# Regrouped second layer, and a last chunk handled in two halves of its 512 columns, in a fused recommendation kernel

### What is the reference?

```python
e = jnp.stack([tbl_0[ids[:, 0]], ..., tbl_49[ids[:, 49]]], axis=1)   # 512 x 50 x 16
gram = jnp.einsum('bid,bjd->bij', e, e)
z = gram[:, I, J]                                                   # the 1225 pairs i < j
h = jnp.concatenate([z, dense_ctx], axis=1)                         # 1241 columns
h = jnp.maximum(h @ W_top1 + b_top1, 0.0)                           # 512
h = jnp.maximum(h @ W_top2 + b_top2, 0.0)                           # 256
y = h @ W_top3                                                      # 512 x 1
```

### What does the change do?

The second layer works on the groups [1], [2], [0, 3] and [4, 5, 6] of chunks (before: [0], [1], [2], [3, 4], [5, 6]); the last, of 128 samples, uses the transposed form. So there are three calls of `top2` and one of `top2_last`, where there were four and one. Chunks 0, 3, 4 and 5 are turned by a plain 128-wide transpose, and DVE adds the partial sums with a reduction ahead of the relu. The results of the first three groups are stored from their column by small DMAs instead of being turned into a row by PE. The last chunk's first layer is computed in two halves of 256 columns in two PSUM banks; each half is copied, turned, put through the relu and fed to the transposed layer by itself. The places of the pieces between the steps move.

```diff
-GROUPED = [[0], [1], [2], [3, 4], [5, 6]]
+GROUPED = [[1], [2], [0, 3], [4, 5, 6]]
+ENDS = len(GROUPED) - 1
+SLOTS = [0, 1, 2, 0]
...
-            sp.wait_ge(row_ready, len(GROUPED) - 1)
-            sp.dma_start(out.rearrange("b one -> one b"), yrow[:, :]).then_inc(stored, 16)
+            for i in range(ENDS):
+                sp.wait_ge(y_ready, i + 1)
+                for c in GROUPED[i]:
+                    n, at = samples(c), place_in(i, c)
+                    to = CHUNKS[c][0] * PER_STEP
+                    sp.dma_start(out[to:to + n, :], y[at:at + n, i:i + 1]).then_inc(stored, 16)
+            sp.wait_ge(row_ready, 1)
+            sp.dma_start(out[BATCH - ENDING:BATCH, :].rearrange("b one -> one b"), yrow[:, :]).then_inc(stored, 16)
...
+            def top1_last(half):
...
+                for k in range(K1 - 1):
+                    w = k % ways
+                    if k == ways:
+                        for v in range(ways):
...
+                            nc.tensor.matmul(half_of[half][n * v:n * (v + 1), own], z_of(c)[:, K1 - 1, :],
+                                             w1[:, K1 - 1, from_w1], start=False, stop=False)
+                    mm = nc.tensor.matmul(half_of[half][n * w:n * (w + 1), :], z_of(c)[:, k, :], w1[:, k, cols],
+                                          start=k < ways, stop=k + ways >= K1 - 1)
+                mm.then_inc(h1_ready, 1)
+
+            def turn_half(half):
...
+                pe.wait_ge(h1_copied, c + half + 1)
+                for m in range(half * MS // 2, (half + 1) * MS // 2):
+                    mm = nc.tensor.matmul(to_turn[half][:, m % (MS // 2), :], h1[:, m * P:(m + 1) * P],
+                                          const[:, C_JOIN:C_JOIN + PER_STEP], start=True, stop=True)
+                mm.then_inc(h1_turned, 1)
...
             def turn(c):
...
-                    if n in JOINS:
-                        mm = nc.tensor.matmul(h1tp[:, m, 0:n], block, const[:, JOINS[n]:JOINS[n] + n], start=True, stop=True)
-                    else:
-                        mm = nc.tensor.transpose(h1tp[:, m, :], block, const[:, C_ID:C_ID + P])
+                    mm = nc.tensor.transpose(h1tp[:, m, :], h1[:, m * P:(m + 1) * P], const[:, C_ID:C_ID + P])
...
             def top2_last():
...
-                pe.wait_ge(h1t_ready, len(CHUNKS))
-                for a in range(2):
-                    for m in range(MS):
-                        mm = nc.tensor.matmul(h2t_of[a], w2[:, m, a * P:(a + 1) * P], h1t[:, i % 2, m, 0:ENDING],
-                                              start=m == 0, stop=m == MS - 1)
-                    mm.then_inc(h2t_ready, 1)
+                for half in range(2):
+                    pe.wait_ge(h1t_ready, len(CHUNKS) + half)
+                    for a in range(2):
+                        for m in range(half * MS // 2, (half + 1) * MS // 2):
+                            mm = nc.tensor.matmul(h2t_of[a], w2[:, m, a * P:(a + 1) * P], h1t[:, SLOTS[i], m, 0:ENDING],
+                                                  start=m == 0, stop=m == MS - 1)
+                        if half:
+                            mm.then_inc(h2t_ready, 1)
...
             middle = {2: [(top1, 0, 0, 4)], 3: [(top1, 0, 4, 8)], 4: [(top1, 0, 8)], 6: [(top1, 1, 0, 3)], 7: [(top1, 1, 3, 6)],
-                      8: [(top1, 1, 7, 9)], 9: [(top2, 0)], 10: [(top1, 2, 4, 7)], 11: [(top2, 1)],
-                      12: [(top1, 3, 6, 10)], 13: [(turn, 3)], 14: [(top1, 4, 10)]}
-            after = {0: [(turn_step, 5)], 3: [(turn_step, 6)], 5: [(turn_step, 7), (turn, 0)], 7: [(top1, 1, 6, 7)],
-                     8: [(top1, 1, 9)], 9: [(turn, 1), (turn_y, 0), (top1, 2, 0, 4)], 10: [(top1, 2, 7)],
-                     11: [(turn, 2), (turn_y, 1), (top1, 3, 0, 6)], 12: [(top1, 3, 10), (top2, 2)],
-                     13: [(turn_y, 2), (top1, 4, 0, 10)], 14: [(turn, 4), (top1, 5, 0, 6)]}
+                      8: [(turn, 0), (top1, 1, 7, 9)], 9: [(top1, 1, 10)], 10: [(turn, 1), (top1, 2, 5, 7)], 11: [(top2, 0)],
+                      12: [(top1, 3, 8)], 13: [(top2, 2)], 14: [(top1, 4, 8)]}
+            after = {0: [(turn_step, 5)], 3: [(turn_step, 6)], 5: [(turn_step, 7)], 7: [(top1, 1, 6, 7)],
+                     8: [(top1, 1, 9, 10)], 9: [(top1, 2, 0, 5)], 10: [(top1, 2, 7)],
+                     11: [(turn, 2), (top1, 3, 0, 8)], 12: [(top2, 1), (turn, 3)], 13: [(top1, 4, 0, 8)], 14: [(turn, 4)]}
...
             turn_last(0)
-            top1(5, 6)
+            top1(5, 0, 6)
             multiply(LAST, 0)
             turn_last(1)
-            turn(5)
+            top1(5, 6)
             multiply(LAST, 1)
-            top1(6)
-            top2(3, 0, 2)
-            turn(6)
-            top2(3, 2)
+            turn(5)
+            top1_last(0)
+            top1_last(1)
+            turn_half(0)
+            turn_half(1)
             top2_last()
-            turn_y(3)
             row_of_last()
...
             def relu_h1(c):
...
-                nc.vector.tensor_scalar(h1t[:, i % 2, :, at:at + n], h1tp[:, :, 0:n], 0.0, None, ALU.max).then_inc(h1t_ready, 1)
+                src = h1tp[:, :, 0:n]
+                if n < P:
+                    parts = h1tp[:, :, :].rearrange("p m (w n) -> p m n w", n=n)
+                    src = h1s[:, :, 0:n]
+                    nc.vector.tensor_reduce(src, parts, AX.X, ALU.add).then_inc(h1_added, 1)
...
+                nc.vector.tensor_scalar(h1t[:, SLOTS[i], :, at:at + n], src, 0.0, None, ALU.max).then_inc(h1t_ready, 1)
```

More of the change, by code:

```diff
@@ L159 @@
 C_FOLD, C_MASK, C_Q, C_QB, C_H, C_QM, C_JOIN = [C_END + x for x in (0, 64, 72, 74, 76, 77, 77 + 2 * CHUNKS_OF)]
-JOINS = {32: C_JOIN, 64: C_JOIN + 32}
-C_ALL = C_JOIN + 96
+C_ALL = C_JOIN + QUAD
 def constants():
@@ L176, in constants @@
     c[:, C_H] = p // DIM
-    for n, at in JOINS.items():
-        c[p, at + p % n] = 1
+    c[p, C_JOIN + p % QUAD] = 1
     return c
@@ L226, in build @@
         h2t = sb("h2t", [P, 2, ENDING])
-        y = sb("y", [P, len(GROUPED)])
-        yrow = emb[0:1, :, :, :].rearrange("p k u x -> p (k u x)")[:, 0:BATCH]
+        y = sb("y", [P, ENDS])
+        yrow = emb[0:1, :, :, :].rearrange("p k u x -> p (k u x)")[:, 0:ENDING]
         flat_w1 = w1[:, :, :].rearrange("p k n -> p (k n)")
@@ L262, in build @@
         h1 = sb("h1", [P, H1])
-        h1t = sb("h1t", [P, 2, MS, P])
+        h1t = sb("h1t", [P, max(SLOTS) + 1, MS, P])
+        h1s = sb("h1s", [P, MS, P // 2])
         h2 = sb("h2", [P, H2])
@@ L273, in build @@
         pick = gram[:, :, :, :].rearrange("p a b n -> p (a b) n")
-        h1_of = [h2p] + [h1p] * (len(CHUNKS) - 2) + [gram[:, STEPS % 2, 0, :]]
-        h2t_of = [gram[:, STEPS % 2, 1, 0:ENDING], tr[:, 0:ENDING]]
+        h1_of = [h2p] + [h1p] * (len(CHUNKS) - 2)
+        h2t_of = [h1p[:, 0:ENDING], tr[:, 0:ENDING]]
+        half_of = [gram[:, STEPS % 2, half, 0:H1 // 2] for half in range(2)]
         sums = [h1p[:, :], h1tp[:, :, :].rearrange("p m b -> p (m b)"), h2p[:, :], h1p[:, :],
@@ L303, in build @@
         alone_gathered, alone_turned, alone_ready = sem("alone_gathered"), sem("alone_turned"), sem("alone_ready")
-        bd_low, bd_high, h1_half = sem("bd_low"), sem("bd_high"), sem("h1_half")
+        bd_low, bd_high, h1_added = [sem(n) for n in ("bd_low", "bd_high", "h1_added")]
         gram_half, gram_ready, z_a, z_b = [sem(n) for n in ("gram_half", "gram_ready", "z_a", "z_b")]
@@ L308, in build, with place_in @@
         h2t_ready, h2t_dve, h2t_act = sem("h2t_ready"), sem("h2t_dve"), sem("h2t_act")
-        y_turned, row_ready = sem("y_turned"), sem("row_ready")
+        row_summed, row_ready = sem("row_summed"), sem("row_ready")
         block = ctx.enter_context(nc.Block())
[L312 to L316, removed]
+        to_turn = [h1tp[:, 0:MS // 2, 0:PER_STEP], h2p[:, 0:MS // 2 * PER_STEP].rearrange("p (m n) -> p m n", n=PER_STEP)]
+        row_at = h2p[0:1, H2:H2 + ENDING]
         def samples(*chunks):
             return sum(len(CHUNKS[c]) for c in chunks) * PER_STEP
+        def place_in(i, c):
+            return samples(*[d for d in GROUPED[i] if d < c])
         def gram_at(k, half):
@@ L424, in _ @@
             sp.dma_start(cols[:, :], cols_in).then_inc(w2_here, 16)
-            sp.wait_ge(row_ready, len(GROUPED) - 1)
-            sp.dma_start(out.rearrange("b one -> one b"), yrow[:, :]).then_inc(stored, 16)
-            sp.wait_ge(stored, 16)
+            stores = 0
+            for i in range(ENDS):
[4 more added lines that the diff above has]
+                    sp.dma_start(out[to:to + n, :], y[at:at + n, i:i + 1]).then_inc(stored, 16)
+                    stores += 1
+            sp.wait_ge(row_ready, 1)
+            sp.dma_start(out[BATCH - ENDING:BATCH, :].rearrange("b one -> one b"), yrow[:, :]).then_inc(stored, 16)
+            sp.wait_ge(stored, 16 * (stores + 1))
         @block.tensor
@@ L551, in top1 @@
                     pe.wait_ge(z_b, CHUNKS[c][-1] + 1)
-                    if 1 < c < len(CHUNKS) - 1:
```

(114 more changed lines are left out.)

### What does the profiler show before the change?

One profiled execution on the slowest core, in us unless ns is written; L12 is line 12 of the kernel. 1 busy time (PEld: TensorE's weight loads), 2 busy tenths in 40 slices (PEclk: granted clock), 3 DMA queues, 4 the chain that ended last, 5 costly groups with the idle time before them and its releaser, 6 DMA issues.

```text
span 149.7 us, 4868 instructions
## 1 busy us (share of the span) xinstructions
PE 129.2 (86%) x2058; PEld 83.7 (56%) x2058; DVE 84.8 (57%) x216; ACT 73.6 (49%) x172; POOL 98.8 (66%) x104
## 2 busy tenths in 40 slices
PE   0385779999799979799789899999999969899894
PEld 0364334544566549456667577678745654456383
DVE  2466999599969218859985827240533170325122
ACT  1357986699377308969855616040504240507010
POOL 1877787777787777777777777777777777720000
PEclk9996899999999999999999999999999999999999
DMA  5989999689810000000001000000000010000000
GB/s 123 345 207 347 355 389 334 181 318 418 289 21 8 5 11 7 11 11 11 11 7 11 7 11 11 7 11 9 9 11 7 11 11 7 7 9 0 4 0 1
DMA packets 8903, 13.28 MB, mean 89 GB/s; under 512 B 3057, under 2 KB 5937, under 8 KB 8626
## 3 DMA queue, kind: packets, MB, share of 16 engines
q1 hardware_dynamic: 4962, 11.41, 22.7%
q0 software_dynamic: 3200, 0.83, 5.3%
q10 hardware_dynamic: 720, 0.75, 1.5%
HBM read 12.94 MB, written 0.03 MB: 87 GB/s over the span
## 4 chain that ended last, share of the span: by engine, by line
PE 43%; POOL 35%; issue 12%; DVE 5%; DMA 3%; ACT 1%
POOL emb L365 32%; PE h1p L567 9%; PE gram L646 5%; PE h2p L605 5%; PE h1p L573 4%; PE h1p L575 4%; PE h1p L574 4%; DVE bd L1001 3%; POOL alone L359 3%; PE h1tp L589 2%; PE gram L567 2%; PE gram L651 2%; PE tr L515 2%; DMA emb<-in_table,rows 2%; DMA ids<-in_idx 1%
## 5 line engine op out<-in xcount | busy, mean ns | idle before, releaser
L365 POOL DMA_INDIRECT emb<-in_table,rows x96 | 94.8, 987 | 32.0 <-issue 29.0
L1001 DVE TENSOR_SCALAR bd<-xt,const 128x200 f32<-128x200 f32 (+1 forms) x85 | 22.2, 326 | 27.2 <-ACT xt L759 22.7
L826 ACT ACTIVATE bd<-xt,const 128x200 f32<-128x200 f32 (+1 forms) x51 | 19.3, 445 | 0.9
L646 PE MATMUL gram<-bd,xt 128*32 128x80 f32 x512 | 17.1, 237 | 3.0 <-DVE bd L1001 3.0
L925 DVE SCALAR_TENSOR_TENSOR masked<-z,const,gram 128x1024 f32<-128x1024 uint8 (+1 forms) x12 | 14.8, 1232 | 7.8 <-PE gram L456 6.7
L646 PEld LDWEIGHTS gram<-bd,xt 128*32 128x32 f32 x512 | 12.4, 111 | 10.6 <-DVE bd L1001 7.2
L759 ACT COPY xt<-tr 128x96 f32<-128x96 f32 x15 | 3.7, 245 | 29.6 <-PE tr L515 29.6
L567 PE MATMUL h1p<-w,z 128*64 128x512 f32 (+1 forms) x72 | 15.8, 602 | 0.4 <-issue 0.4
L443 PE MATMUL gram<-onehot,hi 128*128 128x512 f32 x23 | 11.1, 482 | 4.7 <-issue 2.4
L651 PE MATMUL gram<-bd,xt 128*32 128x24 f32 (+1 forms) x512 | 15.1, 188 | 0.0
L651 PEld LDWEIGHTS gram<-bd,xt 128*32 128x32 f32 x512 | 14.3, 109 | 0.0
(11 more groups left out here) (111 smaller groups left out, 224.9 us busy)
## 6 DMA issues: line engine op xcount, KB each, us to landing
emb<-in_table,rows POOLq DMA_INDIRECT x96, 2.3
z<-scratch SPq DMA_DIRECT2D x2, 768.0 KB, 6.1
bd<-in_mids SPq DMA_DIRECT2D x2, 768.0 KB, 8.5
w<-in_w SPq DMA_DIRECT2D x1, 1536.0 KB, 11.4
w<-in_w SPq DMA_DIRECT2D x1, 1280.0 KB, 8.8
w<-in_tabs SPq DMA_DIRECT2D x4, 256.0 KB, 4.1
w<-in_w SPq DMA_DIRECT2D x2, 512.0 KB, 7.7
z<-scratch SPq DMA_DIRECT2D x1, 640.0 KB, 7.1
```

What stands on the lines that cost most here:

```text
L365: pool.indirect_dma_start(out=emb[:, k, u, h * DIM:(h + 1) * DIM], out_offset=None, in_=table[:, :], in_offset=bass.IndirectOffsetOnAxis(a ...
L646: nc.tensor.matmul(pairs_at(k, b, QUAD * t)[:, :, 0:SET], xt[:, k, b, SET * t:SET * t + QUAD], moving[:, :, SET * t:SET * (t + 1)], start= ...
L826: cp = nc.scalar.mul(bd[:, k % NBD, o, b, :], xt[:, k, b, 0:FIELDS], const[:, C_MASK + o:C_MASK + o + 1])
L1001: cp = nc.vector.tensor_scalar(bd[:, k % NBD, o, b, :], xt[:, k, b, 0:FIELDS], const[:, C_MASK + o:C_MASK + o + 1], None, ALU.mult)
```

### What were the times without the change?

| what | value |
|---|---|
| time, median of 3 runs | 153.05 us (153.01 to 153.52) |
| the profiled execution | 151.52 us, its span 149.7 us |
| busy | PE 129.2 us (86%), DVE 84.8, ACT 73.6, POOL 98.8 |
| mean granted clock of PE | 0.987 of full speed |
| gathers (POOL) | one started every 1.25 us at the end; 2.3 us median from issue to landing |
| first turn of step 13 on PE | 118.99 us; the first of step 12 at 112.68, of step 14 at 127.75 |
| wait of PE for the block diagonals of step 13 | from 119.43 to 121.08 us |
| first layer of the last chunk on PE | 139.51 to 142.51 us |
| last product on PE ends | 147.75 us, 1.95 us before the span does |

### Faster or slower?

Change in run time: +2.2%.

The changed kernel took 156.38 us (median of 4 runs, 155.68 to 160.65) against 153.03 us (median of 4, 151.65 to 153.52): slower, at a ratio of 1.0218 with a 95% interval of 1.0124 to 1.0313. Some executions of every kernel here are disturbed and longer; the medians count them, the ratios don't. The profiled execution took 156.79 us, its span is 155.0 us.

The account below looks back on a forecast made before the run. PE, in program order, was taken to bound the kernel from about step 9, gathers close behind. 2.4 us ahead of the last piece plus 1.0 us behind it gave 3.4 us off, 153.05 to about 149.7 us, range 148.6 to 151.4.

Parts of the forecast that it names:

- 2.4 us won ahead of the last gathered piece: From about step 9 on: some 3.5 us less PE time, last piece turned near 134.3 instead of 136.64 us.
- 1.0 us behind it: Tail after the last gathered piece: 2.0 us saved, less 0.4, 0.3 and 0.3 us, net 1.0 us.
- the gathers keep their landing time: Last gather, issued at 131.24 us, lands some 2.6 us later, so at most 2.7 us can be won.
- the strongest way to slower: Last four steps: small stores and DVE reductions delay gathers and block diagonals over 1 us a step; about 154.2 us; slower 0.04.
- laying a second-layer product into a wait of 1.65 us: At step 13 on PE: a product of 1.92 us is laid into the wait, part of some 3.5 us.
- the shorter turn of chunk 5: Counted ahead of the last piece: a plain turn of 0.59 us instead of about 1.0, like chunks 3 and 4.
- the product of the group of chunks 3 and 4: In the tail: this group leaves, saving 1.06 + 0.95 us.
- The transposed layer: In the tail: 128 columns instead of 64, 16 products, about 2.1 us after 0.84 + 0.89 before.
- its turn waits for its copy in the open: In the tail: the turn of chunk 5 no longer hides in a wait, 0.3 us more.
- The first layer of the last chunk: At the end: two halves cover part of copy and relu; more starts and a wider last relu cost about 0.3 us.

### Why was the prediction wrong?

What was forecast: 149.7 us (148.6 to 151.4), with 2.4 us won ahead of the last gathered piece and 1.0 us behind it. Measured: 156.38 us against 153.03.

**The step that failed is that the gathers keep their landing time.** The forecast let the last gather land about 2.6 us after its issue, and held the new stores, small in bytes, to be a side matter, the strongest way to slower, at a chance of 0.04. In the changed kernel a gather issued 0.34 us before the first column store landed after 8.03 us, PE stood 2.71 us for it, and the DMA engines were busy for 0.50 and 0.61 of their time after the stores instead of about 0.1. Of the engines' time from 95 us on the stores' own packets took 0.4% and those of the gathers 21.4%, where the gathers had taken 5.1% before the change. From the turn of step 9 (a step is 32 samples; its gathered rows are turned on PE) to that of the last gathered piece it took 50.3 us (92.66 to 142.99), and 46.0 us (90.31 to 136.27) with the stores moved behind the last gather. The column stores are the main cause of the outcome: with one wait added on SP, so that they start behind the last gather, the kernel took 150.52 us and 0.9748 of the kernel before; with the stores left at their times but read as contiguous rows, 150.77 us and 0.9737; with only the stores added to the kernel before, 1.0153 of it. Against 1.0218 for the whole change, the column stores cost 0.047 of 153 us, some 7 us, with about 2 us of uncertainty from the intervals. In the one profiled pair 4.4 us of it can be seen between step 9 and the last piece; 2.4 us more of the difference of their spans (155.0 and 148.2) lie ahead of step 9, before any store, and are not the stores' work.

Of these 4.4 us, 2.8 came with the late landing at step 12 (11.10 us from turn to turn instead of 8.32), and 1.7 after the later stores, from the turn of step 14 to that of the last piece (8.33 us instead of 6.67). PE waited for no gather in the second stretch, so late landings explain the first part only.

The slack of the kernel decides how much such a delay costs. A step of 32 samples needs six gathers of 1.25 us each, 7.5 us, and PE needs about as long; before the change PE turned steps 12, 13 and 14 some 1.5, 0.3 and 1.5 us after their last gather had landed (with a landing of 2.4 us). A landing 5.6 us late can't be hidden there. Three such stores cost 2.3 us in the old order; how much of the difference to the four here comes from their number and how much from where they fall wasn't separated.

The Trainium skill's page "DMA: Bandwidth & Descriptors" says in its section "Rules for kernel authors" that a non-contiguous last dimension becomes one descriptor for each element, and in "Specifications" that transfers below 512 B are done as read-modify-write. The trace agrees with the first: SP's queue shows 448 packets more with the column stores and 8 more with rows. Whether the second has a part here no run shows: rows of 64 numbers, 256 B, are below that size as well and did no harm, so being below 512 B isn't enough; it took the single numbers.

**That the last gathered piece would be turned 2.4 us earlier is not borne out either.** Part of it was counted on laying a second-layer product into a wait of 1.65 us, in which PE waited for block diagonals at step 13. The product needs `h1t` of chunk 3, and DVE made that only after the bias of the group before, its relu with the product by `W_top3`, and a reduction of the partial sums: 0.43, 0.46, 0.61 and 0.30 us in a row. PE stood still for 1.28 us after the turn all the same, and then ran the product for 1.97 us: 3.25 us, where the wait and the product had taken 1.65 and 1.92 us apart. With the stores out of the way the profiled execution turned its last piece at 136.27 us, with block diagonals that had begun 0.36 us later than before: some 0.8 us won, not 2.4. PE had less to do on the way, 72.1 us from the first block diagonals on instead of 74.9 (1.9 of them are half of the first layer of chunk 5, which the change moves behind the last piece and the forecast did not count), but it stood idle for 7.4 us instead of 5.2. The forecast also counted the shorter turn of chunk 5 ahead of the last piece, and it lies behind it in both kernels. The last gather had been issued at 132.20 us there, so it was PE's own order that held the rest back, not the landing.

**That the tail would become 1.0 us shorter held.** From the last piece to the end of the span 12.99 us became 12.01. The terms: the product of the group of chunks 3 and 4 is gone (1.06 + 0.95 us). The transposed layer took 0.53 + 3 x 0.45 = 1.88 us for 128 columns, where 2.1 was forecast and 1.73 was spent on 64. Half of the first layer of chunk 5 now lies here, and its turn waits for its copy in the open: from the last piece to the first product of the last chunk 3.37 us instead of 2.80, where 0.3 us more was forecast. The first layer of the last chunk took 2.95 us in two halves instead of 3.00 in one, and its turn 1.12 us in two halves instead of 0.81.

**The forecast of the sum, without the stores, was near:** 0.9748 of 153.03 us is 149.2 us (147.5 to 150.8 by the interval). The spans of the two profiled executions (149.7 and 148.2 us) differ by 1.5 us only, 0.4 of it at the last piece and 1.0 behind it; the one of the kernel before, at 151.52 us, was 1.5 us faster than its median. The ratio of the times gives 3.9 us. So the total came near, but in the one pair that can be read its larger term was missed by two thirds, and how the gain divides between front and tail stays uncertain by 1 or 2 us.

Left open: why the packets of the gathers take longer after a store in single numbers. The reads from 64 to 128 partitions and the 4-byte writes to memory always came together here; no run had one without the other.

### What carries over to other kernels?

A store's price is not its bytes. Before putting a column of one number for each partition into memory while other DMAs are on the critical path, count its pieces; turn it into a row first, or hold it back until the last transfer that anyone waits for has landed. And when work is laid into a wait, follow what that work itself needs: if its input comes from an engine that has a queue of its own at that moment, the wait only changes its name.

### What did the runs show of the hardware?

A store of 64 single numbers (256 bytes) and one of 128 (512 bytes) stretched the landing of a gather issued shortly before it to 6.94 and 8.03 us, from 2.2 to 3.5 us in the kernel before, though the two use different queues (q1 and q0). The 16 DMA engines were busy for half of the 8 us around and after the store of 128 numbers, almost all of it with packets of the gathers. As one row the same number of bytes had no such effect. After the later stores PE also shows two gaps, of 0.35 and 0.43 us, within and behind a row of turns, before work that waits for no semaphore (135.04 and 135.57 us in the changed kernel), which are not there with the stores late. A load of instructions (q8, one packet of 16 KB) started there at 135.97 us, 1.3 us after the turn of step 14, and took 2.4 us, the longest of the run; with the stores late the load in its place started 1.6 us before that turn and took 1.4 us. Whether PE lacked its instructions in the gaps is not shown.
